# Attention-times-value products in four slots of two key blocks instead of eight slots of one

### Which function is being tuned?

```python
B, H, HD = 16, 8, 32
h = relu(layernorm(x))
q, k, v = (h @ Wq + bq), (h @ Wk + bk), (h @ Wv + bv)      # each as (B, 512, H, HD)
scores = einsum('bqhd,bkhd->bhqk', q, k) / sqrt(HD)
scores = scores + (1.0 - adj) * -1e9
attn = softmax(scores, axis=-1)
out = einsum('bhqk,bkhd->bqhd', attn, v).reshape(B, 512, 256)
result = x + (out @ Wo + bo)
```

### What was edited?

The first two key blocks of a group are computed in the slot where block 0 was, and the last two in the slot where block 2 was. Slots 10, 14, 25 and 30 lose their block; slots 4, 12, 20 and 26 have two. The products, their order within a group and their operands are the same.

```diff
-    PV_AT = {4: (1, 0), 10: (1, 1), 12: (1, 2), 14: (1, 3), 20: (0, 0), 25: (0, 1), 26: (0, 2), 30: (0, 3)}
+    PV_AT = {4: (1, (0, 1)), 12: (1, (2, 3)), 20: (0, (0, 1)), 26: (0, (2, 3))}
...
             def side_work(b, slot):
                 if slot in PV_AT:
-                    g, k = PV_AT[slot]
+                    g, blocks = PV_AT[slot]
                     if has(b - g):
-                        attend(b - g, g, k)
+                        for k in blocks:
+                            attend(b - g, g, k)
```

### What did one profiled run look like?

The page is one execution under the profiler, slowest core; times in us unless marked ns, Lnnn a source line. Parts: engine busy times, 40 slices in busy tenths (PEclk is TensorE's granted clock), DMA queues, the critical chain, the costliest instruction groups (busy, mean ns, idle before and its releaser), DMA issues.

```text
span 738.8 us, 16541 instructions
## 1 busy us (share of the span) xinstructions
PE 718.5 (97%) x5028; PEld 527.4 (71%) x5028; DVE 630.8 (85%) x1597; ACT 616.0 (83%) x1461; POOL 220.7 (30%) x271
## 2 busy tenths in 40 slices
PE   6889999999999999999999999999999999999997
PEld 5666777786677777677777677777677777677764
DVE  4798888898988888988898988888988888888874
ACT  2698888898888888888899888889888888888873
POOL 1305214152421615224151421515233161520211
PEclk8999999999999999999999999999999999999999
DMA  6555555453665545565454555545465453545601
GB/s 185 138 141 127 140 146 146 112 136 100 163 143 135 128 108 138 123 169 146 100 141 99 150 143 143 130 101 143 116 172 143 115 138 96 142 114 144 143 30 58
DMA packets 69142, 95.73 MB, mean 130 GB/s; under 512 B 9920, under 2 KB 35776, under 8 KB 69056
## 3 DMA queue, kind: packets, MB, share of 16 engines
q1 hardware_dynamic: 69056, 94.67, 51.3%
HBM read 19.14 MB, written 8.39 MB: 37 GB/s over the span
## 4 chain that ended last, share of the span: by engine, by line
PE 92%; ACT 2%; DVE 2%; issue 2%; DMA 1%; SPq 0%; ACTq 0%; DVEq 0%
PE ps_turn L366 28%; PE ps_job L391 24%; PE ps_scores L355 19%; PE ps_attn L382 17%; PE ps_job L425 2%; PE ps_job L405 2%; DMA mask<-in_adj_dram 1%; ACT probs L636 1%; DVE scores L473 1%; ACT probsT L645 0%; ACT parts L656 0%; DVE probsT L483 0%; DVE hT_lo L498 0%; PE ps_job L439 0%; SPq L217 0%
## 5 line engine op out<-in xcount | busy, mean ns | idle before, releaser
L636 ACT ACTIVATE probs<-scores,neg_max 128x512 f32<-128x512 f32 x512 | 369.5, 722 | 93.2 <-DVE neg_max L473 82.8
L473 DVE CUSTOM_DVE_ANT_0 scores<-ps_scores,mask 128x512 f32<-128x512 f32 x512 | 349.8, 684 | 69.3 <-PE ps_scores L355 60.0
L366 PE MATMUL ps_turn<-ident,probs 128*128 128x128 f32 x2048 | 306.6, 272 | 1.4 <-ACT probsT L645 1.4
L366 PEld LDWEIGHTS ps_turn<-ident,probs 128*128 128x128 f32 x2048 | 253.5, 140 | 47.2 <-ACT probs L636 2.7
L355 PE MATMUL ps_scores<-stacks 128*128 128x512 f32 x512 | 227.6, 445 | 2.9 <-DVE neg_max L473 2.6
L355 PEld LDWEIGHTS ps_scores<-stacks 128*128 128x128 f32 x512 | 96.2, 188 | 114.7 <-DVE neg_max L473 95.0
L645 ACT ACTIVATE probsT<-ps_turn 128x512 f32<-128x512 f32 x304 | 176.1, 579 | 0.3 <-PE ps_turn L366 0.3
L483 DVE COPY probsT<-ps_turn 128x512 f32<-128x512 f32 x208 | 142.6, 686 | 0.4 <-PE ps_turn L366 0.4
L382 PE MATMUL ps_attn<-probsT,v_sb 128*32 128x512 f32 x1024 | 136.0, 604 | 1.1 <-DVE probsT L483 1.1
L322 POOL COPY inv_wide<-row_inv 128x512 f32<-128x512 f32 x32 | 19.7, 616 | 257.8 <-DVE row_inv L515 257.8
L636 ACT ACTIVATION_READ_ACCUMULATOR probs<-scores,neg_max 128x1 f32 x512 | 96.2, 188 | 0.0
(11 more groups left out here) (68 smaller groups left out, 812.1 us busy)
## 6 DMA issues: line engine op xcount, KB each, us to landing
stacks<-parts SPq DMA_DIRECT2D x512, 128.0 KB, 2.5
y<-in_x_dram SPq DMA_DIRECT2D x16, 512.0 KB, 3.9
out_dram<-y SPq DMA_DIRECT2D x32, 256.0 KB, 2.9
x_in<-in_x_dram SPq DMA_DIRECT2D x15, 512.0 KB, 4.0
mask<-in_adj_dram SPq DMA_DIRECT2D x1, 1024.0 KB, 8.4
x_in<-in_x_dram SPq DMA_DIRECT2D x4, 128.0 KB, 2.4
wk_raw<-in_L_gnn_Wk_dram SPq DMA_DIRECT2D x1, 256.0 KB, 3.6
wq_raw<-in_L_gnn_Wq_dram SPq DMA_DIRECT2D x1, 256.0 KB, 3.8
```

The costliest lines, as they stand in the source:

```text
L366: mm = pe.transpose(ps_turn[(b * UNITS + u) % TB][:, block_k], probs[:, u % SR, block_k], ident[:, :])
L473: dve.tensor_tensor_reduce(scores[:, u % SR, :], ps_scores[(b * UNITS + u) % SB][:, :], mask[:, u % TT, :], 1.0, 3e38, ALU.add, ALU.min, n ...
L636: act.activation(probs[:, u % SR, :], scores[:, u % SR, :], ACT.Exp, bias=neg_max[:, u:u + 1], scale=-1.0, accum_out=row_sum[:, u:u + 1]). ...
```

### How long did it take before?

| what | value |
| --- | --- |
| time, median of 3 runs | 742.14 us (740.28 to 742.19) |
| span of the profiled execution | 738.8 us |
| TensorE matmul busy | 718.5 us (97%) |
| VectorE busy | 630.8 us (85%) |
| ScalarE busy | 616.0 us (83%) |
| TensorE in the chain that ended last | 92% of the span |
| mean granted TensorE clock | 0.995 of full speed |
| attention products, busy on TensorE | 136.0 us |

### What was predicted before the run?

TensorE was taken to bound the kernel. Per batch -0.05 - 1.1 + 0.85 + 0.85 = +0.55 us, times 16 is 9, less about 1 in the tail, 8 us slower: 749 us, range 736 to 756.

### Faster or slower?

The kernel now needs 1.5% more time.

With the blocks paired the kernel takes 752.24 us (median, 751.14 to 753.51), against 741.40 us before: a ratio of 1.0148, 95% interval 1.0131 to 1.0166. It is 10.8 us slower.

A forecast was written before the change was run, and what follows sets the result against it.

The forecast's parts named there:

- The saving: Attention blocks on TensorE: alone 1.17 us, appended 0.85; 0.32 us less, four times a batch, 16 batches, about 20 us.
- The transposes of h1: Slot 10's removed block: TensorE there at about 387.6 waits for VectorE's v copy until about 388.3; 0.6 of 1.17 returns.
- The query projection: Slot 14's removed block: h1's second eviction ends near 394.6, projection starts there against 394.71; slots 10 to 15 gain 0.05 us.
- Slots 25 to 31: VectorE nearly back to back, but nothing needs a bank at once; 1.1 us gained with the doubled slot 26.
- The sum: Per batch -0.05 - 1.1 + 0.85 + 0.85 = +0.55 us; times 16 is 9, less about 1 in the tail: 8 us.
- The way in which it could have gone to the other side: Two bank waits shorter or absorbed by VectorE's idle time in projection slots; most of 20 us stays, about 727; faster 0.18.

### Why the kernel became slower, and why the forecast held

The main cause: three of the four attention blocks that were taken out of their slots (10, 14 and 30) had been standing, as work of TensorE, in front of a PSUM bank that VectorE or ScalarE had yet to empty. Pairing shortens TensorE's own work by about 0.31 us a pair, four pairs in each of 16 batches, some 20 us. But a batch became 0.72 us longer instead of 1.24 shorter, so about 1.96 us of waits opened in each, some 31 us; the three waits, read one by one, are 0.62, 0.85 and 0.45 us. The measured difference is 10.8 us (752.24 against 741.40, ratio 1.0131 to 1.0166).

In what follows h0 and h1 are the two halves of the transposed normalised input, made on TensorE in slots 9 and 11; the last v is the value projection before them, whose bank h1 takes over; the query projection of slot 15 takes over the bank of h1, which is copied out in a high part by ScalarE and then a low part by VectorE. The spreading of the row sums in slot 13 stands between.

- **The saving was forecast as 1.17 us for a block alone and 0.85 for one appended to another.** Right. An appended block made its stretch 0.85 to 0.86 us longer, and the stretch that had one appended to slot 20 and lost the one of slot 25, where nothing waited, became 0.34 us shorter. TensorE's busy time fell by 8.4 us while the span grew by 10.6. The Trainium skill, Perfetto Trace Analysis, section "Identifying the Most-Contended Engine", says to optimise the engine with the highest occupancy first, but warns that for TensorE the matmul busy share does not tell how near it is to its limit, and goes by the busy share of the weight loads (and by the share of peak work) instead. The warning fits this case: before the change TensorE's matmuls were busy 97% of the span, its weight loads 71%, VectorE 85%, and less work for TensorE made the kernel longer.
- **The transposes of h1 were forecast to wait for the copy of the last v, giving back 0.6 of 1.17 us.** Right. From the transposes of h0 to those of h1 it took 2.98 us before and 2.43 after, where 1.81 were free; 0.62 us came back. VectorE's copy began 1.70 us after the transposes of h0 in both kernels.
- **The query projection was forecast to wait for the low part of h1, the last of its two copies, so that slots 9 to 15 gain only 0.05 us.** Right in kind; they lost 0.06. From the spreading of the row sums in slot 13 to the projection it took 2.57 us, 0.85 more than the 1.72 that are left of the 2.88 before without the block of slot 14. VectorE's low part began 0.38 us later than before, counted from h0, and not 0.3, and TensorE started 0.06 us after the end of its record (399.38, 399.44); the two are the 0.11 us by which this term was off, within the rounding.
- **Slots 25 to 31 were forecast to need no bank at once and to gain 1.1 us.** The number was nearly right, the reason not. The stretches changed by -0.34, +0.86 and -0.72, which is -0.20, and without slot 20's appended block -1.05. But two blocks out at 1.17 us and one in at 0.85 would be a gain of 1.49 if nothing waited, so the forecast had taken off 0.4 without naming a wait. There was one: the transposes of slot 31 waited for ScalarE's copy of what their bank held, and with the score before them lost about 0.45 us, which the block in slot 30 had covered. That the two agree is luck. The trace of before would have shown it: that copy ended 3.75 us after the start of the score that follows the block of slot 26, and TensorE came to slot 31's transposes after 4.64 us, which without the 1.17 of slot 30's block is 3.47, too early.
- **The sum was forecast as +0.55 us a batch, 749 us.** It was +0.72 a batch; the two small terms above, 0.11 and 0.05 us, are the gap. (The forecast's 8 us on the 742.14 of before would be 750, not 749.) The way in which it could have gone to the other side, waits that are shorter or are absorbed by idle time of VectorE, did not come about: the first wait was as long as reckoned (0.62 us against 0.6), the second a little longer, and the stretch behind them, from the query projection to slot 20, took 6.35 us against 6.34 before.

The runs bear the cause out. With only the group paired whose removed blocks covered little (slots 25 and 30) the kernel took 738.56 us, 2 us less than before; with only the other group paired (slots 10 and 14) it took 755.01, 14.5 us more. So a pair has no fixed cost by being a pair. With all pairs, but the two late banks emptied one slot earlier, both waits vanished and the time was 746.57 us against 740.53; the same earlier copies with the blocks unpaired gave 740.28 against 740.53, nothing. With the two pairs of slots 4 and 12 moved to slots 10 and 14, in front of the two banks, it was 746.12 us against 740.06: those waits vanished, and others appeared behind slots 12 and 4, whose blocks had been cover too.

Two expectations of these runs were wrong. Emptying the two banks earlier was expected to bring 14 us or more and brought 5.7: slots 9 to 15 became 1.28 us shorter, and 0.82 of that came back before slot 20, where TensorE now waited for ScalarE's copies. In these slots TensorE found the next late bank soon after it had passed the first. Moving the pairs in front of the banks was expected to give 739 us (737 to 743) and gave 746.12: the wait behind slot 12 was a little longer than reckoned, and the one behind slot 4 (0.98 us between two scores instead of 0.67) had not been reckoned at all. How much of the 20 us could be had with all hand-overs rearranged was not tried.

The Trainium skill, Perfetto Trace Analysis, section "Optimizing Tensor Performance", advises to rotate independent matmul groups through different PSUM banks so that ScalarE's and VectorE's evacuation of one overlaps the matmuls of the next. The jobs here rotate through two banks, and the two longer waits are where the work between a bank's last use and its next had become too short for the evacuation; the third is in the three banks of the transposes.

### What carries over to other kernels?

Work that an engine does between handing over a buffer and needing it again is cover; before such work is merged or moved, list for each vacated place what is awaited next and when that ends by the trace. Count both from the last thing that the engine itself set going: the low part of h1 ended 3.28 to 3.29 us after the start of slot 13's score in both kernels, while TensorE's own way to the projection fell from 3.66 us by the 1.17 of the removed block. Compare the two for each place, since the answers differ: here one half of the same change was worth -2 us and the other +14.5. And when a wait is removed, look for the next one downstream, for an engine that ran ahead by 1.28 us kept only 0.46 of it.

### What was not expected of the hardware?

- The products of one block (four heads, eight records) take 1.00 us to the start of the next score when alone and add only 0.85 to 0.86 behind another block, and the turn from transposes to them takes 0.53 us where that from transposes to a score takes 0.36. Both gains were as estimated, and with the granted clock at 1.00 in these stretches of both kernels none of it is the clock.
- The profile's "idle before" understates what a wait costs TensorE: before h1 it shows 0.49 us, while the slot became 0.62 us longer than its work; before the query projection 0.63 and 0.85. The record of the transposes ahead is 0.60 us long, and it counts as busy while the next instruction is held, though without a wait that one starts 0.36 to 0.44 us after their start.
